# Mamba scan on Trainium2: rows of B and C sent through DRAM instead of being picked out on TensorE

## Chip, cores, metric

One Trainium2 chip, eight NeuronCores. Every core runs the same program on 4 of the 32 images; no core talks to another. The metric is the device time of the slowest core in microseconds (us). TensorE is PE in the profile, VectorE DVE, ScalarE ACT, GpSimd POOL, SyncE SP.

## What is computed

A small vision tower of four levels: patches, attention, mixture of experts, feed-forward blocks, then a stack of 16 Mamba layers, then a last feed-forward block. The change touches the Mamba stack alone. One of its layers, cut from the reference:

```python
def selective_scan(u, dt, A, Bm, Cm, Dp):
    def step(h, inp):
        u_t, dt_t, B_t, C_t = inp
        dA = jnp.exp(dt_t[:, :, None] * A)
        h = dA * h + (dt_t * u_t)[:, :, None] * B_t[:, None, :]
        y = jnp.einsum('bin,bn->bi', h, C_t)
        return (h, y)
    ...
    return jnp.moveaxis(ys, 0, 1) + u * Dp

def mamba_layer(x, p):
    h = rmsnorm(x, nw)
    u, z = jnp.split(jnp.einsum('blh,ch->blc', h, in_w), 2, axis=-1)
    u = jax.nn.silu(causal_conv(u, cw, cb))
    proj = jnp.einsum('bli,ci->blc', u, xp_w)
    dt_r, Bm, Cm = (proj[..., :R], proj[..., R:R + N], proj[..., R + N:])
    dt = jax.nn.softplus(jnp.einsum('blr,ir->bli', dt_r, dtw) + dtb)
    y = selective_scan(u, dt, -jnp.exp(a_log), Bm, Cm, dp)
    return x + jnp.einsum('bli,hi->blh', y * jax.nn.silu(z), ow)
```

Channels are 192 (H), inner channels 384 (I), states 16 (N), rank 48 (R), tokens per image 36.

## The kernel before

A core's 4 images are two groups of 2 images, 72 tokens each. A step s is one layer of one group, so the stack is 32 steps; step s needs the output of step s - 2 (same group, layer before) and nothing of step s - 1, so the preparation of step s + 1 is laid beside the scan of step s. Inner channels lie on partitions: 3 blocks (j) of 128, each with 72 tokens, 216 columns in all. The 16 states are 8 units of 2 states; a tile of one unit has 2 x 3 x 72 = 432 columns.

A step runs so. `square`, `mean` and `root` make the norm's factor. `u_proj` and `z_proj` are the input products, `scale_u`, `taps` and `clip_u` the convolution on DVE, `exp_u` (three functions on ACT) and `silu_u` its gate; `clip_z`, `exp_z` and `silu_z` do the same for z. From u, `low_proj` makes the 48 rows of rank and `bc_proj` the 32 rows of B and C, three times over on 96 partitions. `copy_low`, `dt_proj`, `exp_dt`, `series_dt` and `soften` make dt; `dt_u` makes dt*u. The B and C rows must stand on all 128 partitions. For this `split` (four instructions on DVE, L1607 to L1615) cuts each fp32 value into three bf16 parts, and `fill` (L1664) multiplies them by columns of ones held in `m_pick`, 32 products a step in six calls, into two PSUM banks. `copy_rows` (L1685) copies the C half to SBUF; the B half is read from PSUM. Per unit then: `drive` (DVE, dt*u times B), `decays` or `exponents` and `unit_decays` (exp(dt*A) on ACT, with products on POOL for units 4 to 7), `scan` (DVE), `read_pool` (POOL, times C) and `sum_y` (PE, adds up the states with an identity). `skip_y` adds u*D, `gate` (DVE) multiplies with silu(z), `out_proj` is the output product and `add_out` (DVE) adds it to x.

The order is written out by hand: each engine has one list of calls (L1840 to L1954), executed in order, with semaphores between engines. SP's list holds only the weights of the coming layers. In DVE's list `scan` of unit 7 is followed by `dt_u`, `silu_z`, two drives, `scan` of unit 0, a drive and `gate`.

Of the kernel before, what the change touches and what calls it, by code (L numbers as in the profile page):

```python
# [33 lines left out]
LAYERS = 16  # L34
# [11 lines left out]
ROWS_PER_BANK = 3  # L46
# [41 lines left out]
def build(nc, a, out):  # L88
# [11 lines left out]
    with ctx:  # L100
# [1063 lines left out]
        def l2_ffn():  # L1164
            keep, w2s = held["l2_ffn_variants"]
            (wq, wk, wv, wo, wos, bo, bos, gw, gb, w1, b1, w2, b2, b2s), loads = held["l2_ffn"]
            with ExitStack() as st:
# [4 lines left out]
                with ExitStack() as st2:  # L1172
                    o_t = sb(st2, "o3_t", [CP, KC, T])
                    attention("at3", "block2", n1, wq, wk, wv, masks[:, 3, :], o_t, also_pool=spread_picks)
# [92 lines left out]
        def l3_mamba_weights(st):  # L1267
            BCR = 2 * ST
            held["m_w_in"] = sb(st, "m_w_in", [CP, SLOTS, KC, 2 * DI])
            held["m_w_norm"] = sb(st, "m_w_norm", [CP, LAYERS, KC])  # L1270
            held["m_w_mid"] = sb(st, "m_w_mid", [128, SLOTS, JC, DR + 3 * BCR + 5])
# [3 lines left out]
            held["m_pick_f"] = sb(st, "m_pick_f", [3 * BCR, BCR])  # L1275
            held["m_pick"] = sb(st, "m_pick", [3 * BCR, BCR, 128], BF16)
            held["m_rest_of"] = sb(st, "m_rest_of", [3 * BCR, 2])


        def load_layer(sp, layer):  # L1280
            got = S(f"m_weights_{layer % SLOTS}").sem
            for name in ("m_w_in", "m_w_mid", "m_w_scan", "m_diag_d"):
                sp.dma_start(held[name][:, layer % SLOTS, :, :], a[name][layer]).then_inc(got, 16)
            sp.dma_start(held["m_w_dt"][:, layer % SLOTS, :], a["m_w_dt"][layer]).then_inc(got, 16)

        def first_mamba_loads(sp):
            sp.dma_start(held["m_pick_f"][:, :], a["m_pick"]).then_inc(S("m_pick_got").sem, 16)
            sp.dma_start(held["m_rest_of"][:, :], a["m_rest_of"]).then_inc(S("m_pick_got").sem, 16)
            sp.dma_start(held["m_w_norm"][:, :, :], a["m_w_norm"]).then_inc(S("m_norm_got").sem, 16)
            for layer in range(SLOTS):  # L1290
                load_layer(sp, layer)


        def spread_picks(pool):
            BCR = 2 * ST
            pool.wait_ge(S("m_pick_got").sem, 32)
            pool.tensor_copy(held["m_pick"][:, :, :], bc(held["m_pick_f"][:, :].unsqueeze(2), [3 * BCR, BCR, 128])).then_inc(S("m_picked").sem, 1)


        def l3_mamba():  # L1300
# [9 lines left out]
            FILLS = 2 * -(-UNITS // ROWS_PER_BANK)  # L1310
            CONV_BANK, DT_BANK, ROW_RING, Y_BANK, DRIVE_RING, OUT_BANK = 0, 1, (2, 3), 4, (5, 6), 7
            x = xn
            w_in, w_norm, w_mid, w_dt, w_scan, diag_d, pick, rest_of = (held["m_" + n] for n in (
                "w_in", "w_norm", "w_mid", "w_dt", "w_scan", "diag_d", "pick", "rest_of"))
            layer_norm(h, xn, "ln8")
            with ExitStack() as st:
# [180 lines left out]
                def taps(dve, s):  # L1497
                    if not there(s):
                        return
                    if s:  # L1500
                        dve.wait_ge(sem["split2"], s)
# [664 lines left out]
```

## Time and profile before

| | us |
|---|---|
| median of 3 runs | 979.54 (976.87 to 980.93) |
| profiled execution | 984.49 |
| span of its slowest core (core 1) | 982.7 |
| spans of the eight cores | 966.8 to 982.7 |
| DVE busy in the span | 718.2 (73%) |
| PE busy in the span | 789.2 (80%) |
| ACT / POOL busy in the span | 551.9 / 402.6 |
| all DMA moved | 37.67 MB |

The stages ahead of the Mamba stack fill the first 270 us or so, the Mamba stack the time to about 947 us, and the last block the rest. Busy shares over the whole span mix these stages. The step number can be read from any instruction that occurs 32 times, such as `gate` on L1804.

### The profile page before, as it was taken

How to read it: one execution, taken by the hardware profiler on the slowest of the kernel's cores; microseconds unless marked ns; L12 is line 12 of the kernel's file. 1: busy time of each engine (PE TensorE's matmuls, PEld its weight loads, DVE VectorE, ACT ScalarE, POOL GpSimd, SP SyncE). 2: the span in 40 equal slices, each digit the busy share in tenths (PEclk: the TensorE clock that was granted, in tenths of full speed). 3: DMA queues.
4: the chain of work that ended last, by engine and by line, in shares of the span. 5: the costliest groups of instructions: out<-in, count | busy, mean ns of one | idle time of the engine just before them, and what ended most of it. 6: DMA issues, size and time to landing. Idle time of an engine off the chain costs nothing. (4 is left out here: it accounts for less than half of the span.)

```text
span 982.7 us, 16999 instructions; the slowest of 8 cores (966.8 to 982.7 us)
## 1 busy us (share of the span) xinstructions
PE 789.2 (80%) x5386; PEld 684.0 (70%) x5386; DVE 718.2 (73%) x1709; ACT 551.9 (56%) x1722; POOL 402.6 (41%) x409
## 2 busy tenths in 40 slices
PE   4865768767668888888888888888887888888866
PEld 3655657656667777777777777768776777777745
DVE  2353324231167899999999999998999989999931
ACT  3132231223455567776677766777667776677621
POOL 1000000010034455556555655565655656555630
PEclk7756857555657788788888888987889878888865
DMA  8203223300000111011110110201112011000010
GB/s 200 68 1 113 67 52 107 102 1 1 1 0 1 26 34 59 1 58 30 31 59 1 59 30 30 59 2 58 27 34 59 1 59 29 31 1 1 1 35 5
DMA packets 17841, 37.67 MB, mean 38 GB/s; under 512 B 4471, under 2 KB 11920, under 8 KB 17528
## 3 DMA queue, kind: packets, MB, share of 16 engines
q1 hardware_dynamic: 17752, 36.59, 13.4%
q8 instruction: 43, 0.70, 0.3%
q14 instruction: 46, 0.38, 0.1%
HBM read 36.47 MB, written 0.11 MB: 37 GB/s over the span
## 5 line engine op out<-in xcount | busy, mean ns | idle before, releaser
L1758 POOL TENSOR_TENSOR m_hid<-m_hid,m_rows 128x432 f32<-128x432 f32 x256 | 279.8, 1098 | 268.2 <-DVE m_hid L1771 216.4
L1792 PE MATMUL ps<-m_hid,ident 128*128 128x216 f32 x1024 | 307.6, 441 | 1.8 <-POOL m_hid L1758 1.7
L1771 DVE TENSOR_TENSOR_SCAN m_hid<-m_decay,ps 128x432 f32<-128x432 f32 x256 | 261.2, 1041 | 0.8 <-ACT m_decay L1707 0.6
L1792 PEld LDWEIGHTS ps<-m_hid,ident 128*128 128x128 f32 x1024 | 220.3, 239 | 7.0 <-POOL m_hid L1758 2.8
L1707 ACT ACTIVATE m_decay<-m_dt,m_a_neg 128x70 f32<-128x70 f32 x768 | 196.8, 340 | 0.0
L1749 DVE TENSOR_TENSOR ps<-m_dtu,ps 128x432 f32<-128x432 f32 x256 | 150.8, 601 | 1.1
L1720 POOL TENSOR_TENSOR m_exponent<-m_dt,m_a_neg 128x432 f32<-128x432 f32 x128 | 116.4, 919 | 18.4 <-DVE m_dt L1654 18.4
L1679 PE MATMUL ps<-m_parts,m_pick 96*128 96x72 bf16 x1024 | 81.2, 225 | 43.4 <-DVE m_parts L1615 35.3
L1679 PEld LDWEIGHTS ps<-m_parts,m_pick 96*128 96x128 bf16 x1024 | 68.5, 118 | 66.2 <-DVE m_parts L1615 39.7
L1526 ACT ACTIVATE m_eu<-m_eu 128x216 f32<-128x216 f32 x32 | 12.3, 383 | 108.5 <-DVE m_eu L1517 108.5
L1732 ACT ACTIVATE m_decay<-m_exponent 128x420 f32<-128x420 f32 x128 | 69.0, 539 | 4.1 <-POOL m_exponent L1720 4.0
L267 POOL MEMSET at_v<- 72x408 f32 x3 | 1.3, 434 | 150.2 <-POOLq L126 150.2
L1460 PEld LDWEIGHTS ps<-m_hn,m_w_in 96*128 96x128 f32 x384 | 49.3, 204 | 15.1 <-issue 15.0
L1506 DVE SCALAR_TENSOR_TENSOR ps<-m_us,m_w_mid,ps 128x70 f32<-128x70 f32 (+2 forms) x288 | 59.0, 282 | 0.0
L1460 PE MATMUL ps<-m_hn,m_w_in 96*128 96x72 f32 x384 | 52.5, 290 | 6.0 <-DVE m_hn L1439 6.0
L1784 PEld LDWEIGHTS ps<-m_u,m_diag_d 128*128 128x128 f32 x192 | 27.6, 217 | 38.6 <-issue 38.6
L1460 PE MATMUL ps<-xn,m_w_in 96*128 96x72 f32 x384 | 52.9, 291 | 0.0
L1784 PE MATMUL ps<-m_u,m_diag_d 128*128 128x72 f32 x192 | 31.7, 308 | 23.8 <-DVE m_yz L1804 23.8
L1460 PEld LDWEIGHTS ps<-xn,m_w_in 96*128 96x128 f32 x384 | 49.1, 205 | 0.0
L1692 ACT ACTIVATE m_rows<-ps 128x432 f32<-128x432 f32 (+1 forms) x96 | 45.1, 469 | 1.8 <-PE ps L1679 1.8
L1815 PE MATMUL ps<-m_yz,m_w_scan 128*96 128x72 f32 x384 | 44.5, 274 | 0.5 <-DVE m_yz L1804 0.5
L1815 PEld LDWEIGHTS ps<-m_yz,m_w_scan 128*96 128x96 f32 x384 | 41.7, 190 | 1.1 <-DVE m_yz L1804 1.1
(279 smaller groups left out, 1171.8 us busy)
## 6 DMA issues: line engine op xcount, KB each, us to landing
m_w_in<-in_m_w_in SPq DMA_DIRECT2D x16, 576.0 KB
m_w_scan<-in_m_w_scan SPq DMA_DIRECT2D x16, 313.5 KB
m_w_mid<-in_m_w_mid SPq DMA_DIRECT2D x16, 223.5 KB
m_diag_d<-in_m_diag_d SPq DMA_DIRECT2D x16, 192.0 KB
moe_w<-in_moe_w SPq DMA_DIRECT2D x2, 1344.0 KB, 10.7
f_w<-in_f_w SPq DMA_DIRECT2D x4, 576.0 KB, 7.3
m_w_dt<-in_m_w_dt SPq DMA_DIRECT2D x16, 73.5 KB
f_w<-in_f_w SPq DMA_DIRECT2D x2, 384.0 KB
```

The costliest lines, as they stand in the source:

```text
L1460: last = pe.matmul(place, w_in[:, slot(s), k, first_col:first_col + 128], source[:, k, :], start=k == 0, stop=k == KC - 1)
L1506: dve.scalar_tensor_tensor(o, images(us[:, j, :])[:, :, :N - back], conv_w(s, j, 3 - back), o, ALU.mult, ALU.add).then_inc(sem["tapped"], 1)
L1679: last = pe.matmul(ps[:, row_bank(s, f), at * W:(at + 1) * W], pick[:, place, :], parts[:, s % 2, :], start=True, stop=True)
L1707: last = act.activation(images(decay[:, s % 2, n, j, :])[:, :, 1:], images(dt[:, s % 2, j, :])[:, :, 1:], ACT.Exp, scale=a_neg[:, slot(s), ...
L1720: engine.tensor_tensor(exponent_of(unit), every_state(dt[:, s % 2, :, :]), scales, ALU.mult).then_inc(sem["exponents_made"], 1)
L1732: act.activation(unit_of(decay, s, unit).rearrange(every_image, t=N)[:, :, 1:], exponent_of(unit).rearrange(every_image, t=N)[:, :, 1:], A ...
L1749: dve.tensor_tensor(driven(unit).rearrange("p (n j t) -> p n j t", n=STATES_PER_UNIT, j=JC), every_state(dtu[:, s % 2, :, :]), row_of_dve( ...
L1758: pool.tensor_tensor(mine, mine, spread(rows[:, s % 2, unit, :]), ALU.mult).then_inc(sem["pool_read"], 1)
L1771: dve.tensor_tensor_scan(unit_of(hid, s, unit).rearrange("p n j t -> p (n j t)"), unit_of(decay, s, unit).rearrange("p n j t -> p (n j t)" ...
L1784: pe.matmul(chunk(Y_BANK, j), diag_d[:, slot(s), j, :], u_of(s)[:, j, :], start=j == 0, stop=False, skip_group_check=True)
L1792: last = pe.matmul(ps[:, Y_BANK, :JW], ident[:, :], hid[:, s % 2, n, :, :].rearrange("p j t -> p (j t)"), start=False, stop=unit == SUM_OR ...
L1815: last = pe.matmul(ps[:CP, OUT_BANK, m * W:(m + 1) * W], w_scan[:, slot(s), j, ST + 1 + m * CP:ST + 1 + (m + 1) * CP], yz[:, j, :], start= ...
```

## The change

Rows of B and C no longer pass through `split`, `fill` and `copy_rows`. `low_proj` and `bc_proj` become one product of 96 rows, `mid_proj`. ACT copies its 32 B and C rows to SBUF (`copy_bc`), SP sends them to DRAM (9 KB, `send_bc`) and loads them back in eight loads, four for B and four for C, each repeated on all 128 partitions (1,152 bytes a partition, 144 KB a load). B is now read from SBUF by `drive`, and dt*u lies in PSUM. Four products of zeros a step (`warm`) are added on PE: two behind `dt_proj`, two between `sum_y` of unit 7 and `skip_y`. Weight loads of a layer are cut into two parts, issued behind the loads of a step. The lists of all engines get a new order; in DVE's, `clip_z` and `silu_z` move up, `gate` comes one drive earlier, and `scale_u` and `add_out` move too.

```diff
+WARMS = 4
...
+            CONV_BANK, DT_BANK, DTU_BANK, Y_BANK, DRIVE_RING, OUT_BANK, WARM_BANK = 0, 1, 2, 4, (5, 6), 7, 3
...
-                dtu = sb(st, "m_dtu", [128, 2, JC, W])
-                rows = sb(st, "m_rows", [128, 2, UNITS, UW])
+                rows = sb(st, "m_rows", [128, 2, 2, UNITS, UW])
...
+                def warm(pe, s, f):
+                    pe.matmul(ps[:, WARM_BANK, :JW], ident[:, :], still[:, :], start=True, stop=True)
...
+                def mid_proj(pe, s):
+                    pe.wait_ge(sem["u_ready"], s + 1)
+                    for j in range(JC):
+                        last = pe.matmul(mid_of()[:MID, :], w_mid[:, slot(s), j, :MID], u_of(s)[:, j, :], start=j == 0, stop=j == JC - 1)
+                    last.then_inc(sem["mid_made"], 1)
...
+                def copy_bc(act, s):
+                    act.wait_ge(sem["mid_made"], s + 1)
+                    if s >= 2:
+                        act.wait_ge(sem["bc_sent"], 16 * (s - 1))
+                    act.activation(bc_rows[BC_AT:BC_AT + BCR, s % 2, :], mid_of()[BC_AT:BC_AT + BCR, :], ACT.Copy).then_inc(sem["bc_copied"], 1)
+
+                def send_bc(sp, s):
+                    if s:
+                        sp.wait_ge(sem["bc_sent"], 16 * s)
+                    sp.wait_ge(sem["bc_copied"], s + 1)
+                    sp.dma_start(sent[s, :, :], bc_rows[BC_AT:BC_AT + BCR, s % 2, :]).then_inc(sem["bc_sent"], 16)
+
+                def spread_rows(sp, s, kind, f, landed):
+                    if s:
+                        sp.wait_ge(landed[f], 16 * s)
+                    first = ST * kind + f * EACH * STATES_PER_UNIT
+                    states_of = sent[s, first:first + EACH * STATES_PER_UNIT, :].rearrange("n t -> (n t)").unsqueeze(0)
+                    sp.dma_start(rows[:, s % 2, kind, f * EACH:(f + 1) * EACH, :].rearrange("p r t -> p (r t)"),
+                                 bc(states_of, [128, EACH * UW])).then_inc(landed[f], 16)
+
+                def spread_b(sp, s, f):
+                    sp.wait_ge(sem["bc_sent"], 16 * (s + 1))
+                    if s >= 2:
+                        sp.wait_ge(sem["driven"], UNITS * (s - 2) + EACH * (f + 1))
+                    spread_rows(sp, s, 0, f, b_landed)
...
                 def drive(dve, s, unit):
-                    dve.wait_ge(sem["filled"], FILLS * s + 2 * (unit // ROWS_PER_BANK) + 1)
+                    dve.wait_ge(b_landed[unit // EACH], 16 * (s + 1))
                     dve.wait_ge(sem["dtu_made"], s + 1)
...
                 def read_pool(pool, s, unit):
-                    pool.wait_ge(sem["rows_copied"], FILLS // 2 * s + unit // ROWS_PER_BANK + 1)
+                    pool.wait_ge(c_landed[unit // EACH], 16 * (s + 1))
...
                     @block.sync
+                        for s in range(0, STEPS):
+                            send_bc(sp, s)
+                            spread_b(sp, s, 0)
...
+                            spread_c(sp, s, 3)
+                            load_next(sp, s, 0)
+                            load_next(sp, s, 1)
...
                     @block.tensor
                         for s in range(-1, STEPS + 1):
-                            fill(pe, s, 1)
                             sum_y(pe, s - 1, 6)
-                            fill(pe, s, 2)
                             sum_y(pe, s - 1, 7)
+                            warm(pe, s, 1)
+                            warm(pe, s, 3)
                             skip_y(pe, s)
                             out_proj(pe, s - 1)
...
+                            mid_proj(pe, s + 1)
                             dt_proj(pe, s + 1)
-                            fill(pe, s + 1, 0)
+                            warm(pe, s + 1, 2)
+                            warm(pe, s + 1, 0)
                             sum_y(pe, s, 5)
...
                     @block.scalar
+                        for s in range(0, STEPS + 2):
+                            copy_bc(act, s - 1)
+                            copy_low(act, s - 1)
+                            exp_dt(act, s - 1)
+                            set_a_next(act, s - 1)
+                            unit_decays(act, s - 2, 7)
+                            decays(act, s - 1, 0)
...
                             decays(act, s - 1, 7)
                             square(act, s)
+                            unit_decays(act, s - 1, 4)
+                            unit_decays(act, s - 1, 5)
                             root(act, s)
+                            unit_decays(act, s - 1, 6)
                             fold_norm_next(act, s)
                             exp_u(act, s)
+                            exp_z(act, s)
...
                     @block.vector
+                        for s in range(-2, STEPS):
                             scale_x(dve, s + 1)
                             taps(dve, s + 1)
                             clip_u(dve, s + 1)
+                            clip_z(dve, s + 1)
+                            drive(dve, s, 5)
+                            silu_u(dve, s + 1)
                             drive(dve, s, 6)
+                            silu_z(dve, s + 1)
                             scan(dve, s, 5)
+                            scan(dve, s, 6)
                             drive(dve, s, 7)
                             series_dt(dve, s + 1)
                             soften(dve, s + 1)
                             scan(dve, s, 7)
                             dt_u(dve, s + 1)
                             drive(dve, s + 1, 0)
                             drive(dve, s + 1, 1)
                             scan(dve, s + 1, 0)
+                            gate(dve, s)
                             drive(dve, s + 1, 2)
                             scan(dve, s + 1, 1)
                             scan(dve, s + 1, 2)
+                            add_out(dve, s)
                             drive(dve, s + 1, 3)
+                            drive(dve, s + 1, 4)
+                            scan(dve, s + 1, 3)
+                            scan(dve, s + 1, 4)
+                            scale_u(dve, s + 2)
```

## Rows read from the trace of the kernel before

**Rows 1.** Busy time by engine, 290 to 950 us: length, PE, PEld, DVE, ACT, POOL, clock, DMA.
```profile
290.00:950.00 660.00, 568.82 (x4020) 492.58 (x4020) 616.50 (x1375) 457.21 (x1494) 386.48 (x380) 0.83 0.10 29
```

**Rows 2.** Instructions of L1804, `gate`: shortest, median, longest ns, first and last start.
```profile
L1804 DVE TENSOR_TENSOR m_yz<-m_zs,ps x32: 371/379/380, 310.2 to 944.2; 128x216 f32<-128x216 f32 x32
```

**Rows 3.** Timeline of DVE, one step: start, length in us, instruction, [idle before].
```profile
623.26 0.37 DVE L1804 TENSOR_TENSOR m_yz<-m_zs,ps 128x216 f32<-128x216 f32 x1
...
625.96 0.29 DVE L1823 TENSOR_TENSOR xn<-xn,ps 96x144 f32<-96x144 f32 x1
...
632.24 0.38 DVE L1517 TENSOR_SCALAR m_eu<-ps 128x216 f32<-128x216 f32 x1
...
635.76 0.20 DVE L1607 CAST m_first<-ps 96x72 bf16<-96x72 f32 x1
...
637.47 0.37 DVE L1523 TENSOR_SCALAR m_ez<-ps 128x216 f32<-128x216 f32 x1
...
638.88 1.04 DVE L1771 TENSOR_TENSOR_SCAN m_hid<-m_decay,ps 128x432 f32<-128x432 f32 x1
639.85 0.36 DVE L1661 TENSOR_TENSOR m_dtu<-m_dt,m_u 128x216 f32<-128x216 f32 x1
640.12 0.38 DVE L1558 TENSOR_TENSOR m_zs<-m_ez,ps 128x216 f32<-128x216 f32 x1
...
642.52 0.61 DVE L1749 TENSOR_TENSOR ps<-m_dtu,ps 128x432 f32<-128x432 f32 x1
643.04 0.37 DVE L1804 TENSOR_TENSOR m_yz<-m_zs,ps 128x216 f32<-128x216 f32 x1
```

**Rows 4.** Timeline of DVE, other steps: two instructions that waited.
```profile
603.49 0.38 DVE L1804 TENSOR_TENSOR m_yz<-m_zs,ps 128x216 f32<-128x216 f32 x1 [0.56 <-PE ps L1792]
...
667.07 0.30 DVE L1823 TENSOR_TENSOR xn<-xn,ps 96x144 f32<-96x144 f32 x1 [1.21 <-PE ps L1815]
```

**Rows 5.** Timeline of ACT in one step.
```profile
612.88 0.38 ACT L1526 ACTIVATE m_eu<-m_eu 128x216 f32<-128x216 f32 x1 [4.08 <-DVE m_eu L1517]
...
613.72 0.38 ACT L1530 ACTIVATE m_eu<-m_eu 128x216 f32<-128x216 f32 x1
614.00 0.54 ACT L1732 ACTIVATE m_decay<-m_exponent 128x420 f32<-128x420 f32 x1
615.26 0.22 ACT L1579 ACTIVATE m_low<-ps 48x72 f32<-48x72 f32 x1 [0.72 <-PE ps L1568]
```

**Rows 6.** Timeline of PE, products merged by line.
```profile
601.29 0.57 PE L1679 MATMUL ps<-m_parts,m_pick 96*128 96x72 bf16 x6
601.66 1.79 PE L1792 MATMUL ps<-m_hid,ident 128*128 128x216 f32 x4
...
608.89 0.94 PE L1792 MATMUL ps<-m_hid,ident 128*128 128x216 f32 x4
...
615.15 0.73 PE L1595 MATMUL ps<-m_u,m_w_mid 128*96 128x72 f32 x6
...
617.83 0.54 PE L1679 MATMUL ps<-m_parts,m_pick 96*128 96x72 bf16 x6 [1.13 <-DVE m_parts L1615]
...
624.48 1.18 PE L1815 MATMUL ps<-m_yz,m_w_scan 128*96 128x72 f32 x12
```

**Rows 7.** Busy time in one microsecond, columns as in Rows 1 (clock before DMA).
```profile
617.00:618.00 1.00, 0.17 (x4) 0.18 (x5) 0.96 (x4) 0.94 (x4) 0.39 (x1) 0.77 0.00 0
```

**Rows 8.** Groups of instructions, the page: busy us, mean ns, idle before.
```profile
L1679 PE MATMUL ps<-m_parts,m_pick 96*128 96x72 bf16 x1024 | 81.2, 225 | 43.4 <-DVE m_parts L1615 35.3
```

**Rows 9.** DMA issues: count, KB each, us from issue to landing; then SP's timeline.
```profile
patches<-in_patches SPq DMA_DIRECT2D x1, 72.0 KB, 1.9
...
m_pick_f<-in_m_pick SPq DMA_DIRECT2D x1, 12.0 KB, 3.0
...
out_h<-h SPq DMA_DIRECT2D x1, 108.0 KB, 1.8
...
423.73 0.43 SPq L1283 DMA_DIRECT2D m_diag_d<-in_m_diag_d  x1
```

More of the change, by code:

```diff
@@ L1660, in dt_u @@
                     dve.wait_ge(sem["stepped"], s + 1)
-                    dve.tensor_tensor(dtu[:, s % 2, :, :], dt[:, s % 2, :, :], u_of(s), ALU.mult).then_inc(sem["dtu_made"], 1)
-                def fill(pe, s, f):
-                    if not there(s):
-                        return
-                    which, kind = divmod(f, 2)
-                    if s == 0 and f == 0:
-                        pe.wait_ge(sem["picked"], 1)
-                    pe.wait_ge(sem["split4"], s + 1)
-                    if kind:
-                        if s or f > 1:
-                            before, fills_ago = (s, which - 1) if which else (s - 1, FILLS // 2 - 1)
-                            pe.wait_ge(sem["driven"], UNITS * before + min(UNITS, (fills_ago + 1) * ROWS_PER_BANK))
-                    elif s or f:
-                        pe.wait_ge(sem["rows_copied"], (s * FILLS + f) // 2)
-                    places = [state + ST * kind for group in units_of(which) for state in range(ST)[states(group)]]
-                    for at, place in enumerate(places):
-                        last = pe.matmul(ps[:, row_bank(s, f), at * W:(at + 1) * W], pick[:, place, :], parts[:, s % 2, :], start=True, stop=True)
-                    last.then_inc(sem["filled"], 1)
-                def units_of(which):
-                    return range(UNITS)[which * ROWS_PER_BANK:(which + 1) * ROWS_PER_BANK]
-                def copy_rows(act, s, f):
-                    if not there(s):
-                        return
-                    act.wait_ge(sem["filled"], FILLS * s + 2 * f + 2)
-                    if s >= 2 and f == 0:
-                        act.wait_ge(sem["pool_read"], UNITS * (s - 1))
-                    mine = units_of(f)
-                    act.activation(rows[:, s % 2, mine.start:mine.stop, :],
-                                   ps[:, row_bank(s, 2 * f + 1), :len(mine) * UW].rearrange("p (r t) -> p r t", t=UW), ACT.Copy).then_inc(sem["rows_copied"], 1)
+                    dve.tensor_tensor(dtu_of(s), dt[:, s % 2, :, :], u_of(s), ALU.mult).then_inc(sem["dtu_made"], 1)
                 def decays(act, s, n):
@@ L1897, in _ @@
                         set_a(act, 0)
[L1898 to L1899 removed]
+                        for s in range(0, STEPS + 2):
[5 more added lines that the diff above has]
+                            decays(act, s - 1, 0)
+                            decays(act, s - 1, 1)
                             decays(act, s - 1, 2)
```

186 lines of the change are left out of this document (71 added, 115 removed).

## The prediction, made before the changed kernel ran

> **What bounds the kernel now.** I read the stages first. In the Mamba stretch DVE is busy 616.5 of 660 us, 93%, against 86% of PE, which is the more flattering number of the two, since its products overlap [rows 1]. Next the step: `gate` runs 32 times, from 310.2 to 944.2 us, so 31 steps take 634 us, 20.45 us each [rows 2]. Then one step of DVE in order of time: from the `gate` at 623.26 to the one at 643.04 DVE never waits, and that step is 19.78 us long [rows 3]. So a step has 19.78 us of work for DVE, and 0.67 us of waiting on average.
>
> Where the waits are is in the same view of the other steps. In 17 of them `gate` waits 0.56 us for PE's `sum_y`; four are longer, with `add_out` waiting 1.2 us for PE's `out_proj` and smaller waits around it [rows 4]; about eight have none. All of them wait for PE, and in all of them PE ran at its lower clock: the same four products of `sum_y` take 0.94 us at 608.89 and 1.79 us at 601.66 [rows 6]. The clock fell to its lower level, half of 2.4 GHz, in the microsecond from 617 [rows 7], when PE had nothing to do for 1.13 us because it waited for `split` [rows 6]. So DVE bounds the step, and PE's clock adds to it from time to time.
>
> **What the change takes from DVE.** `split` goes: from 635.76 to 637.47 DVE does nothing else, 1.71 us [rows 3]. Nothing is added to DVE. `drive` still reads one operand from PSUM and one from SBUF and writes PSUM, only the operands have changed places; `dt_u` now writes PSUM, as `scale_u` reads it, and 216 columns cost 0.36 to 0.38 us either way [rows 3], so I count nothing. The work of a step becomes 19.78 - 1.71 = 18.07 us.
>
> **What the new order gives back.** All 216-column instructions of DVE follow each other at about 0.27 us (639.85 to 640.12), a drive takes 0.52 (642.52 to 643.04), a scan 0.97 (638.88 to 639.85) [rows 3].
> - `silu_u` needs `exp_u`, which starts when `clip_u` ends (0.38) and takes 1.22 us for its three functions (612.88 to 613.72 plus 0.38) [rows 5]; with two hand-overs 1.66 us from the start of `clip_u`. Before, a drive and a scan lay in between. Now `clip_u`, `clip_z` and one drive do, 0.27 + 0.27 + 0.52 = 1.06. DVE waits 0.6.
> - `silu_z` needs `exp_z`, now straight behind `exp_u`: the next function on ACT starts 0.28 us after the last one (613.72 to 614.00) [rows 5], so `exp_z` ends 1.12 us after `exp_u`. DVE has `silu_u` and a drive to do, 0.79. It waits 0.3.
> - `dt_u` is followed at once by the drive that needs it, where `silu_z` lay in between: 0.36 + 0.05 instead of 0.27, 0.15.
>
> Base of a step without other waits: 18.07 + 0.6 + 0.3 + 0.15 = 19.1 us.
>
> **Do the rows of B and C arrive in time?** From the start of `silu_u` to the first drive of the new step DVE does: `silu_u` 0.27, drive 0.52, the wait 0.3, `silu_z` 0.27, two scans 1.94, drive 0.52, the four instructions of dt about 1.1 (637.47 to 638.88 less one 0.27), scan 0.97, `dt_u` 0.41 [rows 3]: 6.3 us. From the same point `silu_u` itself takes 0.36, `mid_proj` 0.73 like the 96-row product of before [rows 6], `copy_bc` 0.22 [rows 5], hand-overs 0.1: 1.4. So 4.9 us are left for two transfers in a row. The trace has no such pair. The nearest rows are a store of 108 KB that landed 1.8 us after its issue, a load of 72 KB into an idle queue in 1.9, and one of only 12 KB that took 3.0 [rows 9]. The pair costs 3.7 to 6.0 us. I take 4.0 (1.8, plus 1.9 and 0.2 for twice the bytes), as the store and the larger load are the rows most like these in packet size. That leaves 0.9 us, of which SP's wake-ups take part. The other seven loads cost 0.43 us of issue each on SP [rows 9]: the first load of C is four issues behind B's, 1.7 us, while the first result that needs it comes two drives and a scan after B, 2.1 us. Its cover is that work; without it POOL would be late by the difference. SP waits on `bc_copied` with only weight loads behind it, and those have steps to spare. I count nothing for DMA on the path.
>
> **PE.** The 32 picking products go: 81.2 us in 32 steps, 2.5 us a step [rows 8]. One product of 96 rows replaces two. Four products of zeros come: as many columns as two units of `sum_y`, 1.9 us at the higher clock, 3.6 at the lower [rows 6]. Two of them lie where PE waited for `split`. The other two lie between the last `sum_y` and `skip_y`, behind which `out_proj` and then DVE's `add_out` wait. At the higher clock they take 0.94 us of which 0.5 us pass while `gate` runs anyway; `out_proj` comes 0.4 us later, and it ended 0.3 us before `add_out` in the step without waits (624.48 + 1.18 against 625.96) [rows 3, 6]. That is hidden or costs 0.1. At the lower clock they take 1.79 us, and `out_proj` is late by 1.0.
>
> `gate` also loses cover. A drive (0.52) and `silu_z` (0.27) no longer lie between `scan` of unit 7 and `gate`; one call of `fill` at the lower clock (0.57) no longer lies ahead of `sum_y` [rows 3, 6]. The wait of 0.56 becomes 0.56 + 0.79 - 0.57 = 0.8 in a step of the lower clock.
>
> **The sum.** Whether the clock still falls is the unknown term. For it: PE keeps its pauses before `mid_proj`, between `mid_proj` and `dt_proj`, and before the last `sum_y`, which waits 1.5 us or more for POOL. Against it: the pause in which it fell is now filled with products. Bounds: never, 0; in every step with the full price, 0.8 + 0.9 = 1.7 us. I take the pattern of before with the new prices: 17 of 31 steps at 0.8 plus some 0.35 of late `out_proj`, four steps at the 1.9 us of before (0.15 + 1.21 + 0.5) plus 1.1: (17 x 1.15 + 4 x 3.0) / 31 = 1.0 us. A step is 19.1 + 1.0 = 20.1 us, 0.35 less than now. Over 31 steps that is 10.9 us. The first steps lose a `split` too, and have the first transfers uncovered; I leave these against each other. The profiled execution took 984.5 us; the same sum gives 973.6 for its like. The median of the runs lies 5 us below the profiled one, so the forecast is 979.5 - 11 = **968.5 us**.
>
> **The rivals.**
> - *The clock holds.* The added products keep PE busy where it paused, the clock stays up, and the base is the step: 19.1 to 19.3. 31 x 1.25 = 39 us less, 940 us (937 to 957 with a few falls left). For it: the pause of 1.13 us is gone. Against it: the other pauses. The Trainium skill (TensorE: Matmul & The Clock Gate, "What's actually happening") says that the throttled state is the default and activity releases it; the rows agree in that the clock fell when PE paused [rows 7].
> - *No change.* The clock falls in every step and both prices are paid nearly in full: 19.1 + 1.35 = 20.45, the step of before, 979 us (975 to 984). That is the case in which the products of zeros don't do what they are for, and DVE waits at `gate` and `add_out` for what `split` cost before. For it: `gate` and `add_out` have no slack left even at the higher clock.
> - *Slower: the rows of B land late.* If the two transfers take 6.0 us, as two loads of the slow kind do [rows 9], the first drive waits 1.1 us plus SP's wake-ups, some 1.5. Part of this falls into the wait at `gate`, since `sum_y` doesn't depend on it: with the forecast's clock 0.75 remains, 20.85 a step, 12 us slower, 992 us (985 to 1005). It begins to cost at about 4.5 us for the pair where the clock holds, and makes the kernel slower than before beyond about 5.7 with the forecast's clock. Against it: the store of 108 KB and the load of 72 KB.
>
> The Trainium skill (DMA: Bandwidth & Descriptors, "Latency and other measured facts") gives HBM access as 0.2 us on average and 2 us at high load. An estimate by that page: two accesses at high load add 3.6 us to the 4.0, and the first drive would wait some 3 us, and 31 x 2.3, some 70 us over the forecast, would remain after the part that `gate` absorbs. No run here shows that load; the mean of the Mamba stretch is 29 GB/s [rows 1], and the loads add some 60.
>
> **How the numbers follow.** Forecast 0.38 (958 to 974), clock holds 0.20, no change 0.20, rows late or another wait on the new chain 0.22. 0.5% is 4.9 us, about what a measurement can tell from no change: faster 0.58, same 0.20, slower 0.22. The range reaches from the clock that holds to the middle of the slow case, 938 to 993.
>
> **What would show it.** `split` gone and no DVE instruction longer: DVE's work of a step near 18.1. Waits of 0.6 before `silu_u` and 0.3 before `silu_z`. First drive of a step: no wait, B landed up to 1 us earlier. `gate` waits of 0.8 only where `sum_y` takes 1.79. I am wrong if the first drive waits for a load, if the granted clock of the stretch goes from 0.83 to 0.95 or more, or if a step without any wait is not near 19.1.

## The result and the profile after

The kernel before takes 978.89 us (median of four runs, 976.87 to 980.93), the changed one 946.88 us (946.49 to 948.8): a ratio of 0.9677 with a 95% interval of 0.9652 to 0.9702, 32 us less. The forecast was 968.5 us, 11 us less, in a range of 938 to 993. The sign and the range held; the size did not, it is three times the forecast. Further down, one of the four runs of the kernel with six products of zeros (961.0 us) had one die at a lower clock and is left out of its median.

The profiled execution took 946.93 us; its slowest core, core 2, has a span of 945.2 us. Its Mamba stretch, as in [rows 1]: windows with busy time of each engine, granted clock, DMA share and GB/s:

```profile
core 2: us, PE busy (x) PEld busy (x) DVE busy (x) ACT busy (x) POOL busy (x), PEclk, DMA share, GB/s
305.00:905.00 600.00, 496.36 (x2954) 426.36 (x2954) 552.23 (x1208) 413.49 (x1378) 370.59 (x366) 0.93 0.31 90
```

DVE is as full as before (92%). The granted clock has gone from 0.83 to 0.93, the transfers from 29 to 90 GB/s. `gate` answers to [rows 2] (minimum, median and maximum duration, first and last start):

```profile
L1791 DVE TENSOR_TENSOR m_yz<-m_zs,ps x32: 350/352/380, 300.3 to 908.2; 128x216 f32<-128x216 f32 x32
```

31 steps in 607.9 us are 19.61 us each, against 20.45. On the other seven cores the same two starts give 19.06 to 19.26. The last of these 31 intervals is short (12.8 us in the changed kernel), because no step is prepared beside it, so an ordinary step is longer than such an average: the 29 between the first and the last take 19.82 us on core 2 and 19.40 over the eight cores, against 20.44 on core 1 and 20.47 over the eight cores before. One step of DVE in order of time, as in [rows 3]:

```profile
505.49 0.38 DVE L1545 TENSOR_TENSOR m_u<-m_eu,ps 128x216 f32<-128x216 f32 x1 [0.47 <-ACT m_eu L1525]
...
506.59 0.38 DVE L1553 TENSOR_TENSOR m_zs<-m_ez,ps 128x216 f32<-128x216 f32 x1 [0.20 <-ACT m_ez L1525]
...
511.41 0.37 DVE L1683 TENSOR_TENSOR ps<-m_dt,m_u 128x216 f32<-128x216 f32 x1
511.91 1.13 DVE L1736 TENSOR_TENSOR ps<-ps,m_rows 128x432 f32<-128x432 f32 x2
...
524.55 0.38 DVE L1545 TENSOR_TENSOR m_u<-m_eu,ps 128x216 f32<-128x216 f32 x1 [0.47 <-ACT m_eu L1525]
```

From `silu_u` to `silu_u` this step takes 19.06 us. `split` is gone; `silu_u` waits 0.47 us for `exp_u` and `silu_z` 0.20 for `exp_z`, and nothing else waits. What the other steps have in addition stands in the waits of DVE in the 500 us from 350, which are some 25 steps: in total, how often, the longest. First the kernel before (core 1), then the changed one (core 2):

```profile
DVE m_yz L1804 <- PE ps L1792: 9.3, 19, 0.6
DVE xn L1823 <- PE ps L1815: 3.6, 3, 1.2
DVE m_us L1491 <- PE ps L1460: 1.6, 3, 0.6
```

```profile
DVE m_u L1545 <- ACT m_eu L1525: 11.7, 25, 0.5
DVE ps L1736 <- DMA m_rows<-m_sent: 10.4, 12, 3.1
DVE m_zs L1553 <- ACT m_ez L1525: 5.1, 26, 0.2
DVE xn L1810 <- PE ps L1802: 3.7, 5, 1.0
DVE m_us L1485 <- PE ps L1454: 2.2, 3, 1.6
DVE m_ez L1518 <- PE ps L1454: 0.4, 1, 0.4
DVE m_yz L1791 <- PE ps L1779: 0.4, 1, 0.4
```

Before, every wait was for PE, 14.5 us. Now 6.7 us are for PE, 16.8 for ACT's two functions, which the forecast had counted, and 10.4 for rows of B, which it had counted at nothing. Core 2 is the worst of the eight: the others wait 2.1 to 4.0 us for PE and 1.9 to 6.3 for rows.

Of the two profiled executions the slowest cores differ by 37.5 us (982.7 and 945.2). 26.1 of these are the 31 steps (31 x 0.84), and 6.0 of the 26.1 are the first interval alone (26.42 us on core 1 of before, 20.38 on core 2 of after). Most of the rest is that core 1 of before came some 10 us later into the Mamba stretch than core 2 of after (`gate` at 310.2 and 300.3). Cores differ by that much in both kernels: in the changed one the first `gate` starts between 299.1 and 310.5.

### The profile page after: what moved, and what is told of

Same layout as the page of the kernel before. It is cut to its first block and busy times, and to the rows that moved or that the text cites. A ratio compares the mean times of both kernels' runs of the same rounds, so it can differ in the third digit from the quotient of the medians.

```text
span 945.2 us, 15231 instructions; the slowest of 8 cores (928.6 to 945.2 us)
## 1 busy us (share of the span) xinstructions
PE 733.7 (78%) x4426; PEld 631.7 (67%) x4426; DVE 673.2 (71%) x1581; ACT 523.2 (55%) x1658; POOL 398.0 (42%) x409
## 5 line engine op out<-in xcount | busy, mean ns | idle before, releaser
L1779 PE MATMUL ps<-m_hid,ident 128*128 128x216 f32 x1024 | 256.1, 390 | 51.9 <-POOL m_hid L1745 50.4
L1779 PEld LDWEIGHTS ps<-m_hid,ident 128*128 128x128 f32 x1024 | 196.0, 209 | 84.9 <-POOL m_hid L1745 82.0
L1698 ACT ACTIVATE m_decay<-m_dt,m_a_neg 128x70 f32<-128x70 f32 x768 | 190.6, 338 | 11.7 <-DVE m_dt L1676 9.7
L1736 DVE TENSOR_TENSOR ps<-ps,m_rows 128x432 f32<-128x432 f32 x256 | 149.1, 605 | 15.4 <-DMA m_rows<-m_sent 13.2
L1411 PE MATMUL ps<-m_still,ident 128*128 128x216 f32 x256 | 70.3, 405 | 0.0
L1411 PEld LDWEIGHTS ps<-m_still,ident 128*128 128x128 f32 x256 | 51.4, 215 | 3.2
L1563 PEld LDWEIGHTS ps<-m_u,m_w_mid 128*96 128x96 f32 x192 | 20.4, 174 | 34.1 <-DVE m_u L1545 33.9
L1563 PE MATMUL ps<-m_u,m_w_mid 128*96 128x72 f32 x192 | 24.6, 267 | 23.9 <-DVE m_u L1545 23.9
L1638 PE MATMUL ps<-m_low,m_w_dt 49*128 49x72 f32 x192 | 29.0, 286 | 17.9 <-ACT m_low L1574 17.9
L1638 PEld LDWEIGHTS ps<-m_low,m_w_dt 49*128 49x128 f32 x192 | 24.3, 191 | 22.7 <-ACT m_low L1574 22.7
```

The lines of the kernel that those rows point to most:

```text
L1411: pe.matmul(ps[:, WARM_BANK, :JW], ident[:, :], still[:, :], start=True, stop=True)
L1563: last = pe.matmul(mid_of()[:MID, :], w_mid[:, slot(s), j, :MID], u_of(s)[:, j, :], start=j == 0, stop=j == JC - 1)
L1638: last = pe.matmul(chunk(DT_BANK, j), w_dt[:, slot(s), j * 128:(j + 1) * 128], low[:, :], start=True, stop=True)
L1698: last = act.activation(images(decay[:, s % 2, n, j, :])[:, :, 1:], images(dt[:, s % 2, j, :])[:, :, 1:], ACT.Exp, scale=a_neg[:, slot(s), ...
L1736: dve.tensor_tensor(driven(unit).rearrange("p (n j t) -> p n j t", n=STATES_PER_UNIT, j=JC), every_state(dtu_of(s)), spread(rows[:, s % 2, ...
L1779: last = pe.matmul(ps[:, Y_BANK, :JW], ident[:, :], hid[:, s % 2, n, :, :].rearrange("p j t -> p (j t)"), start=False, stop=unit == SUM_OR ...
```

## What holds the clock

The theory after the result: the four products of zeros keep PE's clock up, and the forecast had them do too little. The rival: the products do nothing, and the clock is held by the new order of PE's calls. Three kernels take products out of the changed kernel, a fourth puts them into the kernel before.

**All four out.**

```
-  warm(pe, s, 1)
-  warm(pe, s, 3)
   skip_y(pe, s)
...
   dt_proj(pe, s + 1)
-  warm(pe, s + 1, 2)
-  warm(pe, s + 1, 0)
```

> The changed kernel (946.9 us) without any of its four products of zeros a step; nothing else differs and the output is the same. Theory: these products keep TensorE's clock up; without them it falls again in most steps (granted clock of the Mamba stretch back from 0.93 towards 0.83), sum_y takes 1.8 us where it takes 0.94, gate and add_out wait for it, and the kernel lies at 960 to 970 us, near the 968.5 that was forecast with the falls in it. Rival: the products do nothing that counts, the clock is held by the new order of calls on TensorE (no pause for split, no fill between the sums); then the time is 943 to 948 us and the granted clock stays at 0.93.

Measured: 1022.53 us, ratio 1.0452 (1.0393 to 1.0511) to the kernel before. The theory was right in its sign and far too small: the change without its products is a loss of 44 us. The windows of the 500 us from 350 (core 7), and the waits of DVE in them:

```profile
350.00:850.00 500.00, 405.04 (x2053) 355.91 (x2051) 417.44 (x911) 312.59 (x1044) 277.34 (x274) 0.76 0.29 86
```

```profile
DVE ps L1663 <- ACT ps L1656: 18.8, 7, 3.2
DVE xn L1810 <- PE ps L1802: 18.7, 16, 1.2
DVE m_us L1485 <- PE ps L1454: 13.1, 12, 1.6
...
DVE m_yz L1791 <- PE ps L1779: 5.8, 11, 0.6
```

The granted clock is 0.76, below the 0.84 that the same window has in the kernel before. A low clock costs here at places that the forecast had no price for: `series_dt` waits up to 3.2 us where the whole chain from `mid_proj` to `exp_dt` is late, `scale_u` up to 1.6 us for `u_proj`. Between the first and the last `gate` the clock falls about as often as in the kernel before (32 and 31 times a core), but it is low for 42% of that time against 31%. `fill` is the work that the change takes from PE, 2.5 us a step [rows 8]; that its loss is the reason is likely and not shown, since the order of PE's calls changed too and no run takes `fill` away alone.

**Two of the four.** Only the pair behind `dt_proj` is kept, then only the pair ahead of `skip_y`.

> The changed kernel with only the two products of zeros behind dt_proj; the two ahead of skip_y are left out, the output is the same. Theory: the pair behind dt_proj fills the pause in which the clock fell before and does most of the work: 945 to 952 us, granted clock 0.90 or more; out_proj comes 0.5 us earlier, which by itself is worth 0 to 0.2 us a step. Rival: the pair ahead of skip_y is the one that counts, as TensorE waits for gate there: 955 to 970 us, clock below 0.88.

> The changed kernel with only the two products of zeros ahead of skip_y; the two behind dt_proj are left out, the output is the same. Theory: the pause ahead of the last two sums stays open, the clock falls there in many steps: 955 to 970 us, clock below 0.88. Rival: this pair is enough (the clock falls in the wait for gate): 944 to 950 us, clock 0.92 or more.

Measured: 977.4 us, ratio 0.9984 (0.9955 to 1.0013), and 977.49 us, ratio 0.9987 (0.9971 to 1.0003). Both expectations on the first fall, the theory on the second was too low: each pair alone is worth 45 us against none, and with either alone the kernel is where it was before. The granted clock of the same window is 0.85 and 0.83. Neither pair is the one that counts. The clock is low for 25% and 32% of the time between the first and the last `gate`, against 11% with both. With the pair ahead of `skip_y` alone it falls 30 times a core, each time behind one of PE's waits for GpSimd before the last sums, which begin where the other pair stood. With the pair behind `dt_proj` alone it falls 25 times a core, but only 26 of these 204 falls come behind the wait for `gate` that the missing pair would fill; most come behind pauses that the changed kernel has too, and the clock then stays low longer.

**The products in the kernel before.** They stand at the same places; `split`, `fill` and the order stay.

```
+  pe.wait_ge(sem["z_ready"], s + 1)
+  pe.matmul(ps[:, OUT_BANK, :JW], ident[:, :], still[:, :], start=True, stop=True)
...
+  warm(pe, s, 1)
+  warm(pe, s, 3)
   skip_y(pe, s)
...
   dt_proj(pe, s + 1)
+  warm(pe, s + 1, 2)
+  warm(pe, s + 1, 0)
   fill(pe, s + 1, 0)
```

> The kernel before with the four products of zeros added to it at the places that they have in the changed one (two behind dt_proj, two ahead of skip_y, there behind a wait for silu_z, which is over by then); split, fill and the order of calls stay, the output is the same. Theory: the products alone hold the clock, so the waits for TensorE go but split's 1.71 us stay: a step falls from 20.4 to 19.8 to 20.0, 962 to 970 us. Rival: TensorE, with the fills still in its queue, has no room for 1.9 us more a step and delays out_proj and the fills: 979 to 1000 us, with the clock held or not.

Measured: 955.61 us, ratio 0.9757 (0.9731 to 0.9783), 23 us less. That is 6 us below the theory's range and far from the rival:

```profile
350.00:850.00 500.00, 426.04 (x3430) 367.23 (x3428) 493.87 (x1118) 369.23 (x1205) 307.75 (x303) 1.00 0.12 35
```

The clock is 1.00 throughout, DVE is busy for 493.87 of 500 us, and the view of waits has no row for DVE in this stretch. The step is 19.61 us on the slowest core (`gate` from 304.4 to 912.3), the ordinary one 19.78, as long as the step without waits in [rows 3]. So 23 of the 32 us are there with the products alone, without anything else of the change. The clock holds although PE still pauses once in every step for `copy_rows`:

```profile
619.14 0.35 PE L1689 MATMUL ps<-m_parts,m_pick 96*128 96x72 bf16 x6 [1.34 <-ACT m_rows L1702]
```

## The pauses that were left

In the changed kernel the clock still falls 16 to 20 times on each core, against 30 to 32 before. PE in one such step, and the granted clock around the fall:

```profile
583.17 0.73 PE L1563 MATMUL ps<-m_u,m_w_mid 128*96 128x72 f32 x6 [0.76 <-DVE m_u L1545]
584.46 0.89 PE L1638 MATMUL ps<-m_low,m_w_dt 49*128 49x72 f32 x6 [0.56 <-ACT m_low L1574]
...
590.05 1.00 PE L1779 MATMUL ps<-m_hid,ident 128*128 128x216 f32 x4 [0.53 <-POOL m_hid L1745]
```

```profile
585.00:586.00 1.00, 1.00 (x7) 0.93 (x6) 1.00 (x2) 0.59 (x2) 0.67 (x1) 0.88 0.05 9
586.00:589.00 3.00, 3.00 (x9) 2.41 (x9) 2.93 (x7) 2.42 (x9) 2.52 (x4) 0.50 0.42 71
589.00:590.00 1.00, 0.52 (x3) 0.14 (x1) 0.87 (x3) 1.00 (x5) 1.00 (x2) 0.91 0.66 239
```

PE pauses before `mid_proj` (0.76) and `dt_proj` (0.56), and the clock falls in the microsecond from 585. Of the 151 falls on the eight cores 117 come so, right behind these two pauses; 32 come behind PE's pause before the last `sum_y`, 1.5 us or more. In the step shown that last pause is only 0.53 us: at the lower clock the sums ahead of it take longer and use up PE's own wait for GpSimd. DVE does not notice; from one `silu_u` to the next (582.74 to 601.80) it takes 19.06 us, as in the step without a fall. So a fall costs by where it lies, and most of those that are left lie where PE has time.

Two more products fill the first two pauses; a further pair, ahead of the last `sum_y`, the third.

```
   sum_y(pe, s, 4)
+  warm(pe, s + 1, 4)
   mid_proj(pe, s + 1)
+  warm(pe, s + 1, 5)
   dt_proj(pe, s + 1)
```

> The changed kernel (946.9 us) with two more products of zeros a step, one between sum_y of unit 4 and mid_proj, one between mid_proj and dt_proj, where TensorE pauses for 0.77 and 0.56 us; the output is the same. Theory: most of the falls of the clock that are left in the changed kernel (some 20 a core) follow these two pauses; with them filled the clock holds, every core takes the 19.06 us a step that the trace shows where nothing waits for TensorE, and the slowest lies at 930 to 938 us. Rival: the products delay mid_proj and dt_proj by up to 0.4 us each, the rows of B and exp_dt come later by that, and the time is 945 to 960 us whatever the clock does.

Measured: 948.33 us (944.33 to 953.4), ratio 0.9672 (0.9596 to 0.9749), not to be told from the changed kernel. The theory's 930 to 938 failed. The time lies in the rival's range, but not by the rival's cause: from `mid_proj` to `dt_proj` it is 1.29 us as before, and PE still waits 0.40 us ahead of `mid_proj`. The profile shows 3 to 6 falls a core in place of 16 to 20, nearly all behind a pause of 1.5 us or more before the last `sum_y`: most of the falls are gone and no time is gained, which fits the step above.

```
   sum_y(pe, s - 1, 6)
+  warm(pe, s, 6)
+  warm(pe, s, 7)
   sum_y(pe, s - 1, 7)
```

> The changed kernel with six products of zeros and two more between sum_y of unit 6 and sum_y of unit 7, where TensorE waits 1.5 us for GpSimd and where the six left some five falls of the clock a core; the output is the same. Theory: with no pause over 0.6 us left in a step the clock doesn't fall in the Mamba stretch; a step takes 19.0 us on every core, and the kernel 930 to 942 us. Rival: with the falls gone the time is set by late rows of B on single cores, and stays at 944 to 950 us.

Measured: 943.03 us (937.29 to 943.9), ratio 0.9618 (0.9591 to 0.9646), 4 us below the changed kernel, whose interval lies wholly above this one. The theory's range ends at 942, so it is just missed: the clock all but holds (0.98 in the 500 us from 350 of the slowest core), and seven cores have steps of 18.9 to 19.0 us, but core 6 has 19.24 (averages of the 31 intervals).

**Moving `silu_u` behind another drive.** With six products:

```
   drive(dve, s, 5)
+  drive(dve, s, 6)
   silu_u(dve, s + 1)
-  drive(dve, s, 6)
-  silu_z(dve, s + 1)
   scan(dve, s, 5)
+  silu_z(dve, s + 1)
   scan(dve, s, 6)
```

> The kernel with six products of zeros, and silu_u on VectorE behind drive 6 and silu_z behind scan 5, instead of ahead of them; the output is the same. Theory: the waits for exp_u (0.47 us) and exp_z (0.20 us) go, but the first drive of the next step then comes 0.7 us earlier beside the same rows of B, and waits for them: of 0.67 us a step 0.1 to 0.3 are left, 3 to 9 us less than with six products alone. Rival: the rows of B have slack in most steps, all 0.67 us are gained, 20 us less.

Measured: 981.43 us, ratio 1.0036 (0.9998 to 1.0075), 33 us more than with six products in the old place. Both expectations fall. One step of core 2, first POOL, then DVE, then PE:

```profile
587.13 0.92 POOL L1711 TENSOR_TENSOR m_exponent<-m_dt,m_a_neg 128x432 f32<-128x432 f32 x1 [1.31 <-DVE m_dt L1676]
588.18 1.09 POOL L1745 TENSOR_TENSOR m_hid<-m_hid,m_rows 128x432 f32<-128x432 f32 x1
```

```profile
585.83 0.39 DVE L1663 TENSOR_TENSOR ps<-ps,m_ed 128x216 f32<-128x216 f32 x1 [0.74 <-ACT ps L1656]
```

```profile
589.33 1.43 PE L1779 MATMUL ps<-m_hid,ident 128*128 128x216 f32 x4 [2.33 <-POOL m_hid L1745]
```

The waits for `exp_u` and `exp_z` are gone, but `series_dt` now waits 0.74 us for `exp_dt`: the chain from `silu_u` through `mid_proj`, `dt_proj` and `exp_dt` was next, and no time is gained. POOL waits with it, because the product for unit 7 stands behind an exponent that needs dt. So PE's pause before the last `sum_y` grows from 1.5 to 2.3 us, and the clock falls there 28 times a core. In the 500 us from 350 the slowest core's DVE waits 21.9 us for PE and 14.8 for rows of B, against 7.6 and 2.0 with six products in the old order. A change of DVE's order alone cost 33 us, a good part of it by way of PE's clock; no run holds the clock in this order, so the size of that part is not shown.

## The rows of B

The pair of transfers, first SP's issues in one step, then DVE at that step's first drive:

```profile
603.29 0.33 SPq L1592 DMA_DIRECT2D m_sent<-m_bc  x1
605.24 3.95 SPq L1600 DMA_DIRECT2D m_rows<-m_sent  x8
```

```profile
608.63 1.13 DVE L1736 TENSOR_TENSOR ps<-ps,m_rows 128x432 f32<-128x432 f32 x2 [0.52 <-DMA m_rows<-m_sent]
```

The first load is issued 1.95 us behind the send, and the drive goes on 3.4 us after that: 5.3 us for the pair, where 4.0 were taken. To price the wait, the loads fetch what was sent in the step before and stand ahead of the step's own send:

```
-  states_of = sent[s, first:...
+  states_of = sent[max(s - 1, 0), first:...
-  sp.wait_ge(sem["bc_sent"], 16 * (s + 1))
+  sp.wait_ge(sem["bc_sent"], 16 * max(s, 1))
```

With six products of zeros:

> The kernel with six products of zeros, in which the eight loads of a step fetch the rows that were sent in the step before, so that they wait for no send of their own and are issued ahead of it: the same transfers, but never late (the results are of wrong rows of B and C). Theory: the wait of the first drive for the rows is 0.4 us a step in the changed kernel (12.5 us on its slowest core), all of it on VectorE's path: 8 to 14 us less than with six products alone. Rival: the waits for the rows take the place of waits for TensorE and come mostly with falls of the clock; then it is 0 to 4 us less.

Measured: 938.34 us, ratio 0.9565 (0.951 to 0.962): 10.0 us below the kernel with six products, inside the theory's 8 to 14, but the intervals overlap a little. With eight, where the clock holds:

> The kernel with eight products of zeros, in which the loads fetch the rows sent in the step before, as in the run with six (the results are of wrong rows of B and C). Theory: in the changed kernel the pair of transfers is late only in single steps; without those 3 to 10 us less than the same kernel with its own rows. Rival: the rows are in time once the clock is held; no difference, within 2 us.

Measured: 932.01 us (930.62 to 932.57), ratio 0.952 (0.9507 to 0.9533), 11.0 us below the same kernel with its own rows, and the intervals are apart. That is a little over the 3 to 10 of the theory. In the 500 us from 350 DVE waits for nothing but the two functions of ACT:

```profile
DVE m_u L1545 <- ACT m_eu L1525: 12.2, 26, 0.5
DVE m_zs L1553 <- ACT m_ez L1525: 5.2, 26, 0.2
```

`gate` runs from 308.2 to 893.5 on the slowest core, 18.88 us a step as the average of 31 intervals; the ordinary step is 19.07.

The listed waits for rows on the slowest core with eight products, core 6, are only 4.9 us in that window, less than half of the 11. One of its steps shows why: DVE, PE, and then the windows around it:

```profile
532.98 1.13 DVE L1736 TENSOR_TENSOR ps<-ps,m_rows 128x432 f32<-128x432 f32 x2 [2.37 <-DMA m_rows<-m_sent]
```

```profile
535.48 1.52 PE L1771 MATMUL ps<-m_u,m_diag_d 128*128 128x72 f32 x6 [2.13 <-DVE m_yz L1791]
```

```profile
530.00:535.00 5.00, 2.56 (x13) 1.89 (x11) 2.63 (x6) 5.00 (x21) 2.31 (x3) 1.00 0.95 225
535.00:540.00 5.00, 4.52 (x22) 4.48 (x23) 3.80 (x8) 1.05 (x5) 4.14 (x5) 0.55 0.51 149
540.00:545.00 5.00, 5.00 (x22) 4.91 (x21) 3.38 (x8) 1.68 (x6) 3.03 (x3) 0.50 0.00 0
```

A row of B comes 2.37 us late. DVE's `gate` stands behind that drive, so PE waits 2.13 us for `gate`, the clock falls to its lower level, and the step that follows takes 25.55 us in place of 19.07. The late row costs 2.4 us by itself and 6.5 by the clock. In the changed kernel core 2 has such a step too: its longest is 25.45 us.

The Trainium skill (DMA: Bandwidth & Descriptors, "Latency and other measured facts") has HBM access at 0.2 us on average and 2 us at high load. The loads on core 2 of the changed kernel, eight in a row, landed 4.6 us after their issue in the median, from 2.9 to 8.3; the 3 us of waiting in every step that the forecast's estimate made of the Trainium skill's higher figure did not come.

## dt*u in PSUM

With six products, dt*u is put back into SBUF, so that a drive reads two operands from there:

```
-  return ps[:, DTU_BANK, s % 2 * JW:(s % 2 + 1) * JW].rearrange("p (j t) -> p j t", j=JC)
+  return dtu[:, s % 2, :, :]
```

> The kernel with six products of zeros, and dt*u kept in SBUF as in the kernel before, so that drive reads both operands from SBUF; the output is the same. Theory: dt*u in PSUM is what lets a drive keep its 0.6 us with B's rows in SBUF: with two operands in SBUF a drive takes longer while GpSimd reads SBUF, 0.1 to 0.5 us each, eight a step, 25 to 120 us more. Rival: the place of an operand doesn't matter to a drive; the time is that of six products alone within 2 us.

Measured: 1084.35 us, ratio 1.1059 (1.0991 to 1.1127), 136 us more than with six products alone, a little over what the theory allowed. The groups of the changed kernel, then of this one (count, busy time, mean ns of one, idle time ahead):

```profile
L1745 POOL TENSOR_TENSOR m_hid<-m_hid,m_rows 128x432 f32<-128x432 f32 x256 | 277.0, 1101 | 226.0 <-DVE m_hid L1758 173.7
...
L1736 DVE TENSOR_TENSOR ps<-ps,m_rows 128x432 f32<-128x432 f32 x256 | 149.1, 605 | 15.4 <-DMA m_rows<-m_sent 13.2
```

```profile
L1746 POOL TENSOR_TENSOR m_hid<-m_hid,m_rows 128x432 f32<-128x432 f32 x256 | 301.4, 1193 | 278.7 <-DVE m_hid L1759 267.9 <-DMA m_rows<-m_sent 7.1
...
L1737 DVE TENSOR_TENSOR ps<-m_dtu,m_rows 128x432 f32<-128x432 f32 x256 | 249.6, 997 | 17.6 <-DMA m_rows<-m_sent 15.9
```

A drive goes from 605 to 997 ns: 100 us of the 136 are these 256 drives (249.6 - 149.1), the rest wasn't taken apart. POOL's products are longer too. It is not the second SBUF operand by itself: of the 2,048 drives of the eight cores 594 ran beside no GpSimd instruction, and these took 601 to 618 ns; beside one a drive took up to 1,530. The Trainium skill (SBUF — State Buffer, "SBUF: two separate sides") says that a DVE operation with two SBUF inputs and a GpSimd operation that reads SBUF lock the same ports against each other for a whole instruction; the trace agrees, as both engines' instructions grew, and drives only beside GpSimd. What dt*u in PSUM would do by itself, without the other parts, was not tried; without it this kernel is 105 us slower than the kernel before.

## A version that is faster than both

The experiments name what is left of a step: 0.67 us for the two functions of ACT, the late rows, and pauses of PE. Moving `silu_u` alone failed, by the waits in its trace, because too little work was left behind it. In the new order `scan` 4 fills the time ahead of `silu_u`, drives 5 and 6 (together about as long as a scan) lie behind it, `scan` 7 stands ahead of `series_dt`, and POOL takes unit 7 before the exponents that need dt. One of the products ahead of `skip_y` moves between the last two sums. DVE and POOL, cut from the differences to the changed kernel:

```
   clip_z(dve, s + 1)
+  scan(dve, s, 4)
+  silu_u(dve, s + 1)
   drive(dve, s, 5)
-  silu_u(dve, s + 1)
   drive(dve, s, 6)
+  scan(dve, s, 5)
   silu_z(dve, s + 1)
-  scan(dve, s, 5)
   scan(dve, s, 6)
   drive(dve, s, 7)
+  scan(dve, s, 7)
   series_dt(dve, s + 1)
   soften(dve, s + 1)
-  scan(dve, s, 7)
...
   read_pool(pool, s + 2, 6)
+  read_pool(pool, s + 2, 7)
   exponents(pool, s + 3, 4)
-  read_pool(pool, s + 2, 7)
```

> The changed kernel with six products of zeros and another order, made to give every chain its time: on VectorE scan 4 stands between clip_z and silu_u, silu_z behind scan 5, gate ahead of the first scan of the new step and add_out ahead of its third; the other engines follow (sum_y 4 behind dt_proj, unit_decays 7 ahead of exp_u, square ahead of the last two decays, read_pool 7 ahead of the exponents); the output is the same. Theory: the waits of silu_u and silu_z (0.67 us a step) go, and, other than where silu_u alone was moved, one scan more lies between silu_u and the first drive, so neither the chain of dt nor the rows of B take their place: 18.3 to 18.6 us a step, 912 to 930 us. Rival: a chain that is now tighter (square to scale_u, or gate to add_out) ends last instead, the step stays at 19.0 or more: 935 us and over.

Measured: 932.16 us (930.81 to 934.37), ratio 0.9528 (0.9512 to 0.9544) to the kernel before: 47 us less, 15 us below the changed kernel. That is just outside the 912 to 930 of the theory. On core 6 the average of the 31 intervals is 18.60 us (`gate` from 304.6 to 881.3), but the ordinary step, without any wait listed, is 18.76, and the theory's 18.3 to 18.6 was 19.06 less 0.67: the step lost 0.3, not 0.67. Part of the difference is that neighbours now need each other: `scan` 7 starts 0.68 us behind its drive (506.57 to 507.25), where what follows a drive started 0.52 behind it. On the slowest core, 4, the average is 19.00, and its longest waits in the 500 us from 350 are these:

```profile
DVE ps L1736 <- DMA m_rows<-m_sent: 2.6, 3, 1.6
DVE m_yz L1791 <- PE ps L1779: 2.1, 1, 2.1
DVE m_us L1485 <- PE ps L1454: 1.7, 1, 1.7
```

No wait for `exp_u` or `exp_z` is among them. Two more products, in the pauses ahead of `mid_proj` (1.13 us) and ahead of `skip_y` (1.20 us in single steps, 0.57 in the ordinary one):

> The kernel of the new order with one product of zeros more ahead of mid_proj and one more ahead of skip_y, where TensorE still paused for 1.13 and 1.20 us and where the clock fell some four times a core; the output is the same. Theory: the steps lose what the falls left in them, every core comes to 18.6 to 18.7 us a step, and the kernel to 922 to 930 us. Rival: the falls of that order come from late rows of B on single cores, which stay; 930 to 935 us, no different from six products.

Measured: 931.92 us (928.46 to 938.1), ratio 0.9522 (0.9459 to 0.9585): no difference, as the rival said. Its cause is not shown: of the 19 falls left on the eight cores 2 come behind the wait for `gate`, where a late row would show, and 11 still behind PE's pause ahead of `mid_proj`. Its fastest cores come to spans of 910 to 912 us, the slowest to 929; what keeps single cores behind the others was not tried further.

## Why the forecast missed

- **The clock term failed.** The step of the prediction was "I take the pattern of before with the new prices: 17 of 31 steps at 0.8 plus some 0.35 of late `out_proj`, four steps at the 1.9 us of before", 1.0 us a step. In its place DVE's waits for PE are 6.7 us in 25.5 steps, 0.26, on the slowest core and 0.14 over the eight; `gate`, priced at 0.8 in 17 steps, waits once in that window, for 0.4. The forecast had seen that the clock fell in the pause for `split` and that the products fill it, and still carried the number of falls and their price over unchanged. Both changed: 19 falls a core in place of 31, the clock low for 11% of the time in place of 31%, and most of the falls that are left lie ahead of PE's wait for GpSimd, not ahead of `gate`. Of the steps between the first and the last interval 170 have some low clock and take 19.2 us in the median, the 62 without take 19.1; before, all 232 have it and take 20.4. A count of falls belongs to a pause, and their price to what comes next in the step. The rival "the clock holds", with "937 to 957 with a few falls left", had the time and, but for the nineteen falls that were left, the mechanism; it stood at 0.20 against 0.38.
- **The upper bound of that term was too low.** "in every step with the full price, 0.8 + 0.9 = 1.7 us": without the products the step is 21.76 us on the slowest core (`gate` from 305.9 to 980.5), 2.9 us above 18.88, because a low clock also delays `u_proj` and the chain of dt.
- **The base step was right, its terms only nearly.** 19.1 us were forecast; 19.06 is the step shown and 19.07 the ordinary one where no row is late. From 19.78 with `split` and a held clock to 19.07 is 0.71 us a step; the prediction's own terms give 19.78 - 19.1 = 0.68. The two waits were 0.47 and 0.20 for 0.6 and 0.3, and `dt_u` cost 0.23 (511.41 to 511.91, less 0.27) for 0.15; that these misses partly cancel is luck.
- **The operands of a drive cost nothing, as forecast:** 601 ns in the kernel before, 605 after. That dt*u had to move for it, at a price of 0.39 us for each drive, the prediction didn't say.
- **The rows of B were mis-sized.** "I count nothing for DMA on the path": the pair takes 5.3 us in the step shown, not 4.0, and DVE waits 10.4 us in 25.5 steps of the slowest core, 0.4 a step (0.17 over the eight cores). From the issue of the send to the landing of the first load it is 4.4 to 4.9 us in the median of a core. The bounds of 3.7 to 6.0 held for 245 of the 256 pairs; the longest, on core 2, is 7.8. That a late row brings PE's clock down was not in the prediction at all.
- **The rows of C had less cover than forecast.** The prediction set 2.1 us of work against 1.7 of issue and let POOL wait for nothing; on core 2 it waits 21 times in the 500 us from 350, on the other cores for 16.5 to 23.1 us. POOL isn't the bound, and no wait of DVE for POOL is listed.

```profile
POOL m_hid L1745 <- DMA m_rows<-m_sent: 36.6, 21, 2.8
```

The account in medians: the products of zeros in the kernel before take 23.3 us (978.9 to 955.6); the rest of the change, with the clock held as well, 12.6 (to 943.0), where 23.6 would be there if no row were late (to 932.0); the falls that four products leave give back 3.9 (946.9).

## What to carry to other kernels

Where DVE bounds a kernel and waits for PE now and then, look at the granted clock around each wait and at PE's pause ahead of it; a product of zeros in such a pause cost nothing here where it ended before the pause did (the step of the kernel before stayed at 19.78 us), and the products were worth more here than the rest of the change as it stands (23.3 and 12.6 us). Look also at what the low clock delays: a fall ahead of a wait of PE's own cost next to nothing. A change that takes work off an engine that isn't the bound can slow the kernel down by way of that engine's clock, as this one did without its products. Before a wait is taken away by a new order, follow the chain behind it to the next instruction that waits, and see what it does to the pauses of the other engines.

## What was not expected of the hardware

- The clock fell behind two pauses as short as 0.76 and 0.56 us in a row, in a stretch in which PE was busy for 496 of 600 us, and held at 1.00 in the kernel before with its products, where PE pauses 1.34 us at once in every step: the longest pause alone does not tell. Nor does the busy share: in the kernel before PE was busy for a larger one, 86% against 83%, and had the lower clock, 0.83 against 0.93 (at the lower clock the same products also take longer, 1.79 us for 0.94).
- Each of the two pairs of products is worth 45 us alone, and both together 76: no pair can be judged without the other.
- A row that is late by 2.4 us cost another 6.5 us through the clock.
- A drive with both operands in SBUF took 0.39 us more on average, but 0.61 us as ever where no GpSimd instruction ran beside it.
